# Rows of 21 of 32 tiles turned by VectorE and transfers instead of TensorE

**Trace summary.** The page is one execution under the profiler, slowest core; times in us unless marked ns, Lnnn a source line. Parts: engine busy times, 40 slices in busy tenths (PEclk is TensorE's granted clock), DMA queues, the critical chain, the costliest instruction groups (busy, mean ns, idle before and its releaser), DMA issues.

```text
span 160.9 us, 6823 instructions
## 1 busy us (share of the span) xinstructions
PE 152.3 (95%) x3130; PEld 94.9 (59%) x3130; DVE 83.3 (52%) x138; ACT 70.5 (44%) x79; POOL 46.8 (29%) x53
## 2 busy tenths in 40 slices
PE   6998999999999999999999999999999999999950
PEld 4664555446666666666666666666666666664320
DVE  1223345556556665555556655666555556665330
ACT  3845444444443333444444443333344444444500
POOL 3772004442443342222222221112222222222240
PEclk9999999999999999999999999999999999999996
DMA  4586229997777775121211111111111111111131
GB/s 126 150 245 231 85 100 258 391 322 226 247 248 226 239 228 213 67 69 65 73 54 38 47 65 69 69 65 69 69 69 65 69 66 46 37 61 65 65 130 65
DMA packets 7611, 20.49 MB, mean 127 GB/s; under 512 B 1184, under 2 KB 3616, under 8 KB 7584
## 3 DMA queue, kind: packets, MB, share of 16 engines
q0 software_dynamic: 4352, 16.78, 30.1%
q1 hardware_dynamic: 3088, 3.29, 7.0%
q10 hardware_dynamic: 144, 0.00, 0.1%
HBM read 11.67 MB, written 8.40 MB: 125 GB/s over the span
## 4 chain that ended last, share of the span: by engine, by line
PE 91%; ACT 2%; DVE 1%; issue 1%; POOLq 1%; POOL 1%; DVEq 0%
PE ps L459 34%; PE ps L480 32%; PE ps L435 10%; PE ps L413 9%; PE ps L340 1%; PE ps L489 1%; PE ps L393 1%; PE ps L381 1%; ACT L211 1%; POOLq L46 1%; PE ps L364 1%; ACT hid L240 1%; POOL out L189 1%; DVE g L318 0%; DVE t L299 0%
## 5 line engine op out<-in xcount | busy, mean ns | idle before, releaser
L240 ACT ACTIVATE hid<-ps 128x1024 f32<-128x1024 f32 x64 | 62.1, 1020 | 74.7 <-PE ps L459 74.7
L459 PE MATMUL ps<-t,up_w 64*64 64x512 f32 x512 | 63.4, 590 | 0.7 <-DVE t L299 0.7
L189 POOL DMA_INDIRECT out<-g,idx x32 | 30.9, 965 | 102.5 <-DVE g L312 100.1
L480 PE MATMUL ps<-hid,dn 64*64 64x512 f32 x480 | 59.4, 590 | 0.0
L312 DVE TENSOR_TENSOR g<-ps,g 128x512 f32<-128x512 f32 x60 | 41.2, 687 | 26.7 <-PE ps L480 26.7
L285 DVE COPY xp<-ps 128x512 f32<-128x512 f32 x30 | 20.8, 692 | 29.3 <-PE ps L413 29.3
L435 PEld LDWEIGHTS ps<-mix_w,xp 64*64 64x64 f32 x1024 | 25.5, 134 | 13.6 <-issue 8.4
L413 PEld LDWEIGHTS ps<-cond,g 64*64 64x64 f32 x1024 | 25.8, 137 | 12.8 <-issue 9.7
L459 PEld LDWEIGHTS ps<-t,up_w 64*64 64x64 f32 x512 | 23.7, 134 | 13.8 <-issue 13.8
L480 PEld LDWEIGHTS ps<-hid,dn 64*64 64x64 f32 x480 | 22.6, 134 | 12.6 <-issue 11.4
L299 DVE TENSOR_TENSOR t<-ps,mix_b 128x512 f32<-128x512 f32 x32 | 21.8, 682 | 6.9 <-PE ps L435 6.9
(11 more groups left out here) (42 smaller groups left out, 20.4 us busy)
## 6 DMA issues: line engine op xcount, KB each, us to landing
mix_b<-bias_dram SPq DMA_DIRECT2D x3, 256.0 KB, 4.0
up_w<-up_l SPq DMA_DIRECT2D x1, 512.0 KB
dn<-down_l SPq DMA_DIRECT2D x1, 512.0 KB, 6.7
out<-g,idx POOLq DMA_INDIRECT x32
up_w<-up_l SPq DMA_DIRECT2D x2, 128.0 KB, 4.2
dn<-down_l SPq DMA_DIRECT2D x2, 128.0 KB, 5.4
up_w<-up_l SPq DMA_DIRECT2D x1, 256.0 KB, 3.1
dn<-down_l SPq DMA_DIRECT2D x1, 256.0 KB, 4.2
```

Of the source, the lines that this page charges most:

```text
L189: pool.indirect_dma_start(out=out, out_offset=bass.IndirectOffsetOnAxis(ap=idx[:, c, q:q + 1], axis=0), in_=g[:, c, q, :], in_offset=None) ...
L240: nc.scalar.activation(hid[:, r % 2, c, :, :], ps[:, HB + 2 * c:HB + 2 * c + 2, :], ACT.Gelu).then_inc(s_gelu, 1)
L459: last = nc.tensor.matmul(ps[half(j), HB + 2 * n + e, :], up_w[half(e), c, n * P + j * DH:n * P + (j + 1) * DH], t[half(e), r % 2, :], sta ...
L480: last = nc.tensor.matmul(ps[half(e), YB + i, :], dn[half(i), c, e, n, :], hid[half(i), r % 2, n, e, :], start=(n == 0), stop=(n == MC - 1))
```

**Starting point.**

| | before |
|---|---|
| median time (3 runs, 162.88 to 163.6) | 162.88 us |
| profiled execution, its own time | 163.65 us |
| its span in the profile | 160.9 us |
| mean granted TensorE clock | 0.991 |
| busy: TensorE matmul / VectorE / ScalarE / GpSimd | 152.3 / 83.3 / 70.5 / 46.8 us |
| chain that ended last: share of TensorE | 91% |
| of it `down` / `up` / `mix` / `trans` | 32 / 34 / 10 / 9% |
| weight loads of `trans` / `mix`, mean of one | 137 / 134 ns |
| VectorE copy `xp<-ps` 128x512, 30 of them | 20.8 us, 692 ns each |
| ScalarE Gelu 128x1024, 64 of them | 62.1 us, 1020 ns each |

**Task.**

```python
att = softmax(mlp(cond_128))
agg_w = einsum('bk,koi->boi', att, weight)
y = einsum('boi,bih->boh', agg_w, x) + (att @ bias_k)[:, :, None]
t = y.reshape(2048, 1024)[:, perm].reshape(2048, 16, 64)
t = gelu(einsum('bhd,hdm->bhm', t, up))
t = einsum('bhm,hmd->bhd', t, down).reshape(2048, 1024)[:, argsort(perm)]
out = x + t.reshape(32, 64, 1024)
```

**Modification.** For tiles 11 to 31 TensorE no longer transposes. VectorE turns each chunk's three later quarters at once, in blocks of 32x32 (four operations for a chunk, `turn`, at the ends of eight steps), into `turned`; a block stays in its group of 32 partitions, and 16 transfers for a chunk, issued by SyncE, move the groups into `xp_rest`, from which `mix` reads its stationary operand with a stride of 12 elements. Tiles 0 to 10 keep their transposes; the copies of tiles 2 to 10 move from VectorE to ScalarE, behind the step's two Gelus. The gathers of the later quarters are put in another order, two of them ahead of the first scatter, and the loads of `up_w` and `dn` are issued at other points.

```diff
+SQ = 32
+GROUPS = P // SQ
+RESTP = (QT - 1) * PAIRS
+TURNED = CHUNKS + 3
+TURN_ORDER = [3, 4, 5, 6, 7, 0, 1, 2]
+TURN_STEP = [2, 3, 5, 7, 9, 11, 12, 14]
...
+        turned = sb("turned", [P, 2, GROUPS, SQ, RESTP])
+        xp_rest = sb("xp_rest", [P, CHUNKS, HEADS, DH, RESTP])
...
             load_dn(0)
-            sp.wait_ge(s_gathered[2], 16)
+            sp.wait_ge(s_gathered[1], 16)
             load_up(1)
             load_dn(1)
-            sp.wait_ge(s_gathered[CHUNKS - 1], 16)
+            sp.wait_ge(s_gathered[3], 16)
             load_up(2)
             load_dn(2)
+            sp.wait_ge(s_gathered[CHUNKS - 1], 16)
+            load_up(3)
+            load_dn(3)
...
+            for i, c in enumerate(TURN_ORDER):
+                sp.wait_ge(s_turned, i + 1)
+                for d in range(GROUPS):
+                    for k in range(GROUPS):
+                        sp.dma_start(xp_rest[k * SQ:(k + 1) * SQ, c, d // 2, (d % 2) * SQ:(d % 2 + 1) * SQ, :],
+                                     turned[d * SQ:(d + 1) * SQ, i % 2, k, :, :]).then_inc(s_spread[c], 16)
...
             for c in range(CHUNKS):
                 gather(c)
+            for c in (3, 4):
+                gather_rest(c)
+            pool.wait_ge(s_gathered_rest[3], 16)
+            gather_rest(5)
+            pool.wait_ge(s_gathered_rest[4], 16)
+            gather_rest(0)
             pool.wait_ge(s_idx, QT)
             for r in range(TILES):
                 scatter(r)
-                if r < CHUNKS:
-                    gather_rest(r)
+                if r < 4:
+                    gather_rest((6, 1, 7, 2)[r])
...
+            def take_xp(r):
+
+                if not 2 <= r < TURNED:
+                    return
+                act.wait_ge(s_trans, r + 1)
+                act.wait_ge(s_mix, r - 1)
+                nc.scalar.activation(xp[:, r % 2, :, :], ps[:, ZB:ZB + 2, 0:HALF], ACT.Copy).then_inc(s_xp, 1)
...
                 if r == 0:
                     take_rest()
+                take_xp(r + 2)
...
-            def take_xp(r):
-
-                if not 0 <= r < TILES:
-                    return
-                dve.wait_ge(s_trans, r + 1)
-                if r >= 2:
-                    dve.wait_ge(s_mix, r - 1)
-                nc.vector.tensor_copy(xp[:, r % 2, :, :], ps[:, ZB:ZB + 2, 0:HALF]).then_inc(s_xp, 1)
+            def turn(i):
+
+                c = TURN_ORDER[i]
+                dve.wait_ge(s_gathered_rest[c], 16)
+                if i >= 2:
+                    dve.wait_ge(s_spread[TURN_ORDER[i - 2]], 16 * GROUPS * GROUPS)
+                for k in range(GROUPS):
+                    h, f = k // 2, k % 2
+                    rows = g[:, c, 1:QT, :].rearrange("p q (a h f s) -> p (q a) h f s", h=2, f=2, s=SQ)[:, :, h, f, :]
+                    last = nc.vector.transpose(turned[:, i % 2, k, :, :].rearrange("p s a -> p a s"), rows)
+                last.then_inc(s_turned, 1)
...
-                take_xp(r + 2)
+                if r in TURN_STEP:
+                    turn(TURN_STEP.index(r))
...
             def trans(r):
 
-                if not 0 <= r < TILES:
+                if not 0 <= r < TURNED:
                     return
                 q, c = r // CHUNKS, r % CHUNKS
                 if q == 0:
                     pe.wait_ge(s_gathered[c], 16)
-                elif q == 1:
+                else:
                     pe.wait_ge(s_gathered_rest[c], 16)
...
-                q = r // CHUNKS
-                pe.wait_ge(s_xp, r + 1)
+                q, c = r // CHUNKS, r % CHUNKS
+                if r < TURNED:
+                    pe.wait_ge(s_xp, r + 1)
+                elif r < TURNED + CHUNKS:
+                    pe.wait_ge(s_spread[c], 16 * GROUPS * GROUPS)
...
                     pair = q * PAIRS + a
                     for h in range(2):
                         for j in range(2):
+                            rows = xp[half(h), r % 2, j, a * DH:(a + 1) * DH] if r < TURNED else \
+                                xp_rest[half(h), c, j, :, pair - PAIRS]
                             last = nc.tensor.matmul(ps[half(j), ZB + h, HALF + a * CH:HALF + (a + 1) * CH],
-                                                    xp[half(h), r % 2, j, a * DH:(a + 1) * DH],
-                                                    mix_w[half(h), pair, :],
+                                                    rows, mix_w[half(h), pair, :],
                                                     start=True, stop=True)
```

More of the change, by code:

```diff
@@ L99, in adaln_ffn @@
         s_trans, s_xp = sem("s_trans"), sem("s_xp")
+        s_turned = sem("s_turned")
+        s_spread = [sem(f"s_spread{c}") for c in range(CHUNKS)]
         s_mix, s_t = sem("s_mix"), sem("s_t")
@@ L160, in _ @@
                              ).then_inc(s_mixb[q], 16)
-            load_up(3)
-            load_dn(3)
+            for i, c in enumerate(TURN_ORDER):
[4 more added lines that the diff above has]
+                                     turned[d * SQ:(d + 1) * SQ, i % 2, k, :, :]).then_inc(s_spread[c], 16)
             sp.wait_ge(s_scattered, TILES * 16)
```

**After the run.** Slower: a run takes 21.3% more time than it did.

| | before | after |
|---|---|---|
| median time | 162.88 us | 197.92 us (4 runs, 196.47 to 198.54) |
| ratio | | 1.2133, 95% interval 1.2071 to 1.2195 |
| span of the profiled execution | 160.9 us | 194.4 us |
| busy: TensorE matmul / VectorE / ScalarE / GpSimd | 152.3 / 83.3 / 70.5 / 46.8 us | 160.4 / 85.9 / 75.5 / 46.6 us |
| mean granted TensorE clock | 0.991 | 0.934 |

The kernel is 35.0 us slower.

What follows compares the result with a forecast made beforehand. TensorE, 95% busy, was taken to bound the kernel, with the down projection waiting for VectorE. 162.9 - 4.6 (shorter steps) + 1.6 (copies) = 159.9, plus 0.6 for turn overruns: 160.5 us, range 156.5 to 167.5.

Steps and rivals of the forecast that it cites:

- some steps in hand: The 128 transfers from `turned` to `xp_rest` were said to have time to spare; no time for them in the sum.
- the transposes' 9.7 us: TensorE, 21 tiles: removing 32 transposes per tile frees 0.46 us each, 9.7 us at most; less than half expected to arrive.
- the loop: Down projection, three VectorE operations, next down projection: does not shrink, so the step falls only about 0.22 us, 4.6 us over 21 tiles.
- a way to the other side: Elements 48 bytes apart slow the turns twofold or the mix's weight loads: about 167 us; slower in all had chance 0.34.
- The block turns: VectorE, 4 x about 0.5 us, just fitting its 2.2 us gap before the next tile's first residual add; 0.6 us added for overruns.
- The copies on ScalarE: Nine tiles' copies behind both Gelus end some 0.3 us later: 0.1 us on each step, 0.7 us at the start, 1.6 us.

**Why the prediction was wrong.**

The prediction gave 160.5 us (156.5 to 167.5); the kernel took 197.92 us.

- **The main cause of the measured outcome is the number of transfers on one queue.** The 16 transfers of a chunk are issued one after the other by SyncE, about 0.63 us from start to start, and the 128 of them fill its queue for 89.6 us, from 27.5 to 117.1 us. VectorE waited 16.7 us for them in its turns, TensorE 8.7 us in the mix, and 9.7 us more in the down projection for the adds that stood behind a waiting turn. With the transfers and the waits for them left out the kernel took 167.00 us, 30.9 us less. It is their count and not their bytes: with a quarter of the bytes in 128 transfers it took 199.67 us (a single run), with all the bytes in 32 transfers 169.52 us.
- **The step that failed** was one sentence: that the 128 transfers had "some steps in hand". It counted steps and put the transfers' time in the sum at nothing. Eight turns stand in steps 2 to 14, about 12 steps of 4.4 us or 53 us, and the queue needs 89.6 us for their transfers. An order of size was to be had before the change: the trace of the kernel before shows most of SyncE's loads issued in 0.33 to 0.51 us each, and 128 times that is 42 to 65 us, with next to nothing to spare.
- **That less than half of the transposes' 9.7 us would arrive, because the down projection waits for VectorE's second residual add**, failed as a mechanism too. It was to take the step from 4.37 to about 4.15 us, with the down projection about 0.2 us behind that add. With no transfers and contiguous weight loads the down projection started 0.05 us after the add and the step was 3.96 us: of the 0.46 us of a tile's transposes 0.41 us arrived, and the add held the step by 0.05 us at most. That run took 158.66 us, 4.6 us below the kernel before. That this total is less than half of 9.7 us, and equal to the 4.6 us that the prediction put on the loop, is luck: 17 steps gain 0.41 us each, 7.0 us, and four steps with a turn and the start give some 2 us back. The run uses no turned rows, so it bounds what the idea could gain; no run has that gain with the rows in use.
- **The stride of the mix's weight loads** was named as a way to the other side, to about 167 us, and being slower was given the smaller chance; the slow loads happened. The mean load went from 134 to 228 ns, the mix from 0.46 to 1.01 us, which takes back all that a step gained: the steady step became 4.45 us against 4.37 us. With the transfers left out the kernel took 167.00 us with strided loads and 158.66 us with contiguous ones, 8.3 us less. So this rival was priced about right; beside the transfers it is the smaller cost.
- **The block turns** were put at 0.5 us each and took 844 ns: 2.9 us for a chunk and not 2.0. In the run with contiguous loads and no transfers the Gelus of successive tiles start 4.56 us apart where a turn stands and 3.96 us where none does, so an overrun cost 0.6 us in each of four late steps. In that run the early turns, with the transposes still on TensorE, overran into slack: the steps stayed at 4.37 us.
- **The copies on ScalarE** were sized at 0.1 us in each of nine steps and 0.7 us at the start. In that same run the early steps showed 4.37 us as before, so the steps paid nothing; at the start, the step from the first tile's second Gelu to the next tile's first took 5.42 us against 4.24 us, and how much of that is the copy was not separated.

The sum by the medians: the change without transfers and stride -4.6 us, the stride +8.3 us, the transfers +30.9 us; together +34.6 us, and 35.0 us were measured (the kernel before had 162.88 us beside the changed kernel and 163.28 us beside these runs). Part of the 30.9 us is TensorE's clock, which fell after the stops; how much was not separated.

**What to carry to other kernels.**

When a change replaces compute by many small transfers, price first the queue that issues them: count of transfers times the issue time that the trace shows, against the time until the first reader and until the buffer is needed again. An in-order engine should not wait for a transfer in front of work that the critical engine needs. And price the layout at the reader: a transfer that leaves the rows interleaved moves the cost into every weight load that reads them.

**What the runs showed of the hardware.**

- A transfer from SBUF to SBUF held SyncE's queue for a median of 0.59 us with 48 KB (32 rows of 1536 bytes), the same 0.59 us with a quarter of the bytes, and 0.68 us with 192 KB. The Trainium skill (DMA: Bandwidth & Descriptors, section "Rules for kernel authors") says that spreading transfers over several issuing engines does not help bandwidth and only saves issue time. Here the transfers whose issues filled one engine's queue cost 30.9 us of the 35.0 us. No run here spread them, so what that would save is not shown.
- A 64x64 fp32 weight load lasted a mean of 134 ns with contiguous columns, 170 ns with columns 12 bytes apart, and 227 ns with 48 bytes. The Trainium skill (SBUF — State Buffer, section "Door 1: The DMA port swizzle") says that each access to a new line of 16 bytes pays a penalty, and that fp32 can be strided by up to 4 elements for free. The trace agrees that the longer distance costs more, and disagrees that a stride of 3 elements is free for these loads: the step grew from 3.96 us to between 4.10 and 4.12 us.
- TensorE's granted clock fell after the stops. The windows of the changed kernel (us, then busy us and count of each engine, granted clock, DMA share, GB/s):

```profile
119.60:123.30 3.70, 3.70 (x28) 1.27 (x28) 1.29 (x2) 1.02 (x1) 0.96 (x1) 0.50 0.09 33
126.30:128.20 1.90, 1.90 (x28) 0.73 (x28) 1.29 (x2) 0.77 (x1) 0.06 (x1) 1.00 0.00 0
```

The matmuls in question, in the timeline:

```profile
118.50 1.37 PE L476 MATMUL ps<-mix_w,xp_rest 64*64 64x64 f32 x32 [5.28 <-DMA xp_rest<-turned]
...
119.64 3.64 PE L499 MATMUL ps<-t,up_w 64*64 64x512 f32 x16
...
126.33 1.89 PE L499 MATMUL ps<-t,up_w 64*64 64x512 f32 x16
```

In the first window, behind a mix that had waited 5.3 us for the transfers, the clock is 0.50, its lower level (1.2 GHz), and the 16 matmuls of an up projection spread over 3.64 us; in the second it is 1.00 (2.4 GHz), and they take 1.89 us.
